# First layer of a four-layer graph network: neighbour sums before the weights, and sixty identity transposes at the start

## The diff under test

The order of the two products in the first layer is exchanged: x is scaled by dis and split without the weights, summed over neighbours with x as the stationary operand (so that the sums come out turned, features on partitions, in two banks a chunk), and the sums are copied, split and multiplied by W0T in split parts. All 16 blocks of adj are loaded for the degrees. The buffers for adjT become 13 slots of a pair (512 KB) and four slots of adj. The order of pairs becomes tile by tile. The weights of the second layer are loaded earlier, and its jobs are reordered. Sixty transposes of the identity into bank 6, which nothing reads, stand at TensorE's start.

```diff
+SLOTS0 = 13
+NATS = 4
...
-        order = [(q, c) for n in range(NC - 1) for q, c in
-                 [(q, n) for q in range(n)] + [(n, c) for c in range(n + 1)]]
-        order += [(NU - 1, c) for c in range(NC - 1)] + [(q, NC - 1) for q in range(NU)]
-        pairs0 = [(UJ * q + 2 * i, c) for q, c in order for i in range(UJ // 2)]
+        NP = NT // 2
+        pairs0 = [(m, c) for m in range(NP - 2) for c in range(NC)]
+        pairs0 += [(NP - 2, 0), (NP - 2, 1), (NP - 1, 0), (NP - 1, 1)]
+        pairs0 += [(m, c) for c in range(2, NC) for m in (NP - 2, NP - 1)]
...
         @parts.sync
...
+            load_natural(0)
+            load_natural(1)
+            load_x(0)
+            load_pair(0)
             sp.dma_start(asa[:, :], T["a_sa"][0, :].rearrange("(k p) -> p k", p=P),
                          allow_slow_non_contiguous=True).then_inc(gw_loaded, 16)
             sp.dma_start(WsaT, weight("W_saT")).then_inc(gw_loaded, 16)
+            load_pair(1)
+            load_pair(2)
+            load_natural(2)
+            load_pair(3)
+            load_natural(3)
+            load_x(1)
+            for m in range(1, NP - 3):
+                load_pair(4 * m)
+                load_pair(4 * m + 1)
+                load_natural(2 * m + 2)
+                load_pair(4 * m + 2)
+                load_natural(2 * m + 3)
+                load_x(m + 1)
+                load_pair(4 * m + 3)
...
         @parts.scalar
...
+            def copy_sums(c):
+                TH, _ = turned_sums(c)
+                act.wait_ge(done0, last_pair[c] + 1)
+                if c == 1:
+                    act.wait_ge(w0_split, 1)
+                    act.wait_ge(w1_split, 2)
+                if c >= 2:
+                    act.wait_ge(rows_out0, 2 * (c - 1))
+                for k in range(DK):
+                    act.activation(TH[:, k, :], PS[:, 2 * c + k, :], ACT.Copy).then_inc(copied_a0, 1)
...
+            copy_sums(2)
+            job_high(act, 0)
+            job_high(act, 1)
+            copy_sums(3)
...
         @parts.tensor
...
             def product(n):
-                t, c = pairs0[n]
+                m, c = pairs0[n]
                 pe.wait_ge(low0, n + 1)
...
-                    for i in range(TC):
-                        cols = slice(i * P, i * P + P)
-                        mh = MH[:, n % PAIRS0, r, cols]
-                        ml = AL[c][:, t + r, cols]
-                        for k, (m, u) in enumerate(((mh, UH), (mh, UL), (ml, UH))):
-                            last = pe.matmul(PS[:, 2 * c + i // 2, (i % 2) * D:(i % 2) * D + D],
-                                             m, u[:, t + r, :],
...
+                    pe.wait_ge(features0, 2 * m + r + 1)
+                    last = tile_product(pe, 2 * m + r, MH[:, n % PAIRS0, r, :], ML0[:, n % SLOTS0, r, :], 2 * c)
                 last.then_inc(done0, 1)
 
+            def rows(c):
+                TH, TL = turned_sums(c)
+                pe.wait_ge(low_a0, DK * (c + 1))
+                for j in range(TC):
+                    last = small_product(pe, PS[:, 2 * c + j // 2, (j % 2) * D:(j % 2) * D + D],
+                                         TH, TL, W0H, W0L, j)
+                    if j % 2:
+                        last.then_inc(rows_out0, 1)
+
             pe.wait_ge(made, 4)
-            pe.wait_ge(w0_loaded, 16)
-            turn_x(0)
-            transform(0)
-            turn_x(1)
-            transform(1)
-            turn_x(2)
...
+            for i in range(60):
+                pe.transpose(PS[:, 6, 0:P], ident[:, :], ident[:, :])
+            product(0)
+            attention_vectors()
+            product(1)
+            product(2)
+            pe.wait_ge(gw_made, 1)
+            for n in range(3, last_pair[1] + 2):
                 product(n)
...
+            pe.wait_ge(w0_split, 1)
+            rows(0)
+            product(last_pair[2])
+            rows(1)
+            product(last_pair[3] - 1)
+            product(last_pair[3])
+            rows(2)
+            prepare_job(pe, 0)
+            prepare_job(pe, 1)
+            rows(3)
+            prepare_job(pe, 2)
+            prepare_job(pe, 3)
+            pe.wait_ge(rows_read0, 3 * TC)
+            prepare_job(pe, 4)
+            prepare_job(pe, 5)
...
         @parts.vector
...
+            low(n + 5)
+            low_sums(0)
+            low(n + 6)
+            low_sums(1)
+            low(n + 7)
+            take_rows(0)
+            row_variances(0)
+            low_sums(2)
+            take_rows(1)
+            normalise_rows(0)
+            row_variances(1)
+            low_sums(3)
+            normalise_rows(1)
+            job_low(v, 0)
+            job_low(v, 1)
+            take_rows(2)
+            row_variances(2)
+            job_low(v, 2)
+            job_low(v, 3)
+            take_rows(3)
+            normalise_rows(2)
+            row_variances(3)
+            job_low(v, 4)
+            job_low(v, 5)
+            normalise_rows(3)
...
-        for kind, some in (("turn", early), ("edge", early), ("turn", last), ("support", early),
-                           ("edge", last), ("support", last)):
+        for kind, some in (("turn", (0, 1)), ("edge", (0,)), ("turn", (2,)), ("edge", (1,)), ("turn", (3,)),
+                           ("edge", (2,)), ("support", (0, 1, 2)), ("edge", (3,)), ("support", (3,))):
...
-        N_EARLY = DK * (NC - 1)
+        N_EARLY = 3 * DK
```

More of the change, by code:

```diff
@@ L215, in graph_kernel @@
         with ExitStack() as lay:
-            AL = [AL0] + [sb(lay, f"AL{c}", [P, NT, CW], F32R) for c in range(1, NC)]
+            sb(lay, "below_ML0", [P, 10 * D + 4 * N])
+            ML0 = sb(lay, "ML0", [P, SLOTS0, 2, CW], F32R)
         with ExitStack() as lay:
-            A = [ring] + [sb(lay, f"A{c}", [P, NT, CW]) for c in range(1, NC)]
+            sb(lay, "below_rows", [P, 10 * D])
+            natural = sb(lay, "natural", [P, NATS, N])
+            A = sb(lay, "A", [P, SLOTS0, 2, CW])
@@ L219, in graph_kernel @@
             MH = sb(lay, "MH0", [P, PAIRS0, 2, CW], F32R)
-            TT = sb(lay, "TT0", [P, 2, CW])
-            W0T = sb(lay, "W0T_sb", [P, DK, D])
+            W0H = sb(lay, "W0H", [P, DK, D], F32R)
+            W0L = sb(lay, "W0L", [P, DK, D], F32R)
             bias0 = sb(lay, "bias0", [P, D])
-            XT0 = A[NC - 1][:, NT - 4:NT - 2, :]
-            WsaT = A[NC - 1][:, NT - 2, :].rearrange("p (k d) -> p k d", k=DK)
-            avec = GW[:, 2:4, :].rearrange("p a d -> p (a d)")
-        order = [(q, c) for n in range(NC - 1) for q, c in
-                 [(q, n) for q in range(n)] + [(n, c) for c in range(n + 1)]]
@@ L238, in graph_kernel @@
[L238 to L247, removed]
@@ L248, in graph_kernel @@
-        xt_out, xt_copied = sem("xt_out"), sem("xt_copied")
-        xw_out, xw_copied = sem("xw_out"), sem("xw_copied")
+        W0T, WsaT = (ring[:, i, :].rearrange("p (k d) -> p k d", k=DK) for i in (10, 11))
+        avec = GW[:, 2:4, :].rearrange("p a d -> p (a d)")
+        NP = NT // 2
+        pairs0 = [(m, c) for m in range(NP - 2) for c in range(NC)]
+        pairs0 += [(NP - 2, 0), (NP - 2, 1), (NP - 1, 0), (NP - 1, 1)]
+        pairs0 += [(m, c) for c in range(2, NC) for m in (NP - 2, NP - 1)]
@@ new lines, in graph_kernel @@
+        last_pair = {c: max(n for n, p in enumerate(pairs0) if p[1] == c) for c in range(NC)}
+        x_loaded = [sem(f"x_loaded{m}") for m in range(NP)]
+        pair_loaded = [sem(f"pair_loaded{i}") for i in range(SLOTS0)]
+        nat_loaded = [sem(f"nat_loaded{i}") for i in range(NATS)]
+        nat_summed = [sem(f"nat_summed{i}") for i in range(NATS)]
+        w0_loaded, w0_high, w0_split = sem("w0_loaded"), sem("w0_high"), sem("w0_split")
+        b0_loaded, gates_loaded = sem("b0_loaded"), sem("gates_loaded")
@@ L259, in xw_bank, with turned_sums @@
[L259 to L276, removed]
+        def turned_sums(c):
+            at = NT - 2 * DK * (c % 2 + 1)
+            return T0[:, at:at + DK, :], T0[:, at + DK:at + 2 * DK, :]
@@ L295, in _, with load_x, load_pair @@
-            load_x(0)
-            sp.dma_start(W0T[:, :, :], weight("W0T")).then_inc(w0_loaded, 16)
+            def load_x(m):
+                t = slice(2 * m, 2 * m + 2)
+                sp.dma_start(X[:, t, :], x_rows[:, t, :]).then_inc(x_loaded[m], 16)
+            def load_pair(n):
+                m, c = pairs0[n]
+                if n >= SLOTS0:
+                    sp.wait_ge(done0, n - SLOTS0 + 1)
+                sp.dma_start(A[:, n % SLOTS0, :, :], adj_halves[m, :, :, c * CW:c * CW + CW])\
+                    .then_inc(pair_loaded[n % SLOTS0], 16)
@@ L307, in _ @@
             sp.dma_start(WsaT, weight("W_saT")).then_inc(gw_loaded, 16)
[L308 to L330, removed]
+            load_pair(1)
[12 more added lines that the diff above has]
+                load_pair(4 * m + 3)
+                if m == 1:
+                    sp.dma_start(bias0[:, :], T["b0"].partition_broadcast(P)).then_inc(b0_loaded, 16)
```

(291 more changed lines are left out.)

80 lines of the change are left out of this document (10 added, 70 removed).

## What the kernel has to compute

```python
def _L0_gnn_ref(x, adj, W, b):
    deg = adj.sum(axis=1)
    dis = (deg + 1e-8) ** (-0.5)
    a_norm = dis[:, None] * adj * dis[None, :]
    h = a_norm @ x
    return h @ W.T + b
x = _layernorm(x + _L0_gnn_ref(x, adj, W, b), axis=-1)
# then L1 (attention by scores x W W' x'), L2 (gates and attention), L3 (adj @ (x W' + b)), each with the residual and the norm
```

## Where the time went without the edit

| | |
|---|---|
| median of 3 runs | 667.31 us (665.64 to 669.24) |
| profiled execution | 667.37 us, span 665.6 us |
| mean granted TensorE clock | 0.996 |
| TensorE busy | 640.3 us, 96% of the span |
| VectorE busy | 555.1 us, 83% |
| ScalarE busy | 395.5 us, 59% |
| GpSimd busy | 130.4 us, 20% |
| HBM read | 84.55 MB |

### One profiled run, no edit

One profiled execution on the slowest core, in us unless ns is written; L12 is line 12 of the kernel. 1 busy time (PEld: TensorE's weight loads), 2 busy tenths in 40 slices (PEclk: granted clock), 3 DMA queues, 4 the chain that ended last, 5 costly groups with the idle time before them and its releaser, 6 DMA issues.

```text
span 665.6 us, 10631 instructions
## 1 busy us (share of the span) xinstructions
PE 640.3 (96%) x4040; PEld 572.9 (86%) x4040; DVE 555.1 (83%) x996; ACT 395.5 (59%) x629; POOL 130.4 (20%) x140
## 2 busy tenths in 40 slices
PE   5899999999999999999998999999999999999996
PEld 4789999988899999999986778888888878888896
DVE  1766679698889899999989999889989987967666
ACT  4639933244555665665789989689678436433320
POOL 0015331144033334344336000000100110100001
PEclk9899999999999999999999999999999999999999
DMA  8999951000312213133232333212212163284501
GB/s 322 383 397 374 385 202 64 1 1 1 127 65 84 107 64 128 66 125 103 88 130 70 96 106 115 96 65 95 86 59 78 65 214 126 81 298 128 190 1 63
DMA packets 38225, 87.32 MB, mean 131 GB/s; under 512 B 3232, under 2 KB 10016, under 8 KB 34592
## 3 DMA queue, kind: packets, MB, share of 16 engines
q1 hardware_dynamic: 38176, 86.65, 37.1%
HBM read 84.55 MB, written 2.10 MB: 130 GB/s over the span
## 4 chain that ended last, share of the span: by engine, by line
PE 73%; DVE 15%; issue 3%; DMA 3%; SPq 2%; ACT 2%; POOL 1%; POOLq 0%; DVEq 0%; ACTq 0%
PE PS L160 18%; PE PS L510 13%; PE PS L871 10%; PE PS L1636 9%; PE PS L840 7%; PE PS L174 7%; PE PS L858 3%; PE PS L1650 3%; DMA X<-x 2%; DVE WL L1053 1%; PE PS L844 1%; DVE Zacc L1804 1%; DVE EL L1742 1%; DMA A<-adj 1%; DVE EM L1734 1%
## 5 line engine op out<-in xcount | busy, mean ns | idle before, releaser
L201 POOL TENSOR_TENSOR rstd<-rstd,mhalf 128x4 f32<-128x4 f32 (+1 forms) x13 | 17.4, 1340 | 329.7 <-DVE rstd L196 329.7
L510 PE MATMUL PS<-UH,MH 128*128 128x256 f32 x256 | 73.6, 288 | 2.6 <-DVE UL L594 2.6
L942 ACT ACTIVATE WH<-PS 128x512 fp32r<-128x512 f32 x64 | 37.7, 595 | 64.5 <-PE PS L858 64.4
L510 PE MATMUL PS<-UL,MH 128*128 128x256 f32 x256 | 73.1, 286 | 0.0
L510 PE MATMUL PS<-UH,AL 128*128 128x256 f32 x256 | 73.0, 285 | 0.0
L1398 ACT ACTIVATE MH<-ring 128x1024 fp32r<-128x1024 f32 x32 | 33.8, 1059 | 50.9 <-PE PS L1636 34.3
L1014 POOL TENSOR_TENSOR row_dots<-X,GW 128x256 f32<-128x256 f32 x64 | 52.7, 857 | 55.8 <-DVE X L1087 41.5
L871 PE MATMUL PS<-UH,WH 128*128 128x256 f32 x192 | 56.0, 292 | 0.3 <-DVE WL L1053 0.3
L160 PE MATMUL PS<-EH,UH 128*128 128x512 f32 x128 | 52.5, 410 | 2.7 <-DVE EL L1742 2.7
L871 PE MATMUL PS<-UH,WL 128*128 128x256 f32 x192 | 54.3, 283 | 0.0
L871 PE MATMUL PS<-UL,WH 128*128 128x256 f32 x192 | 54.3, 283 | 0.0
(11 more groups left out here) (216 smaller groups left out, 2011.4 us busy)
## 6 DMA issues: line engine op xcount, KB each, us to landing
ring<-adjT SPq DMA_DIRECT2D x20, 1024.0 KB, 5.5
ring<-adj SPq DMA_DIRECT2D x16, 1024.0 KB, 4.8
ring<-adjT SPq DMA_DIRECT2D x32, 512.0 KB, 3.6
A<-adj SPq DMA_DIRECT2D x12, 1024.0 KB, 9.7
A<-adjT SPq DMA_DIRECT2D x12, 1024.0 KB, 11.8
X<-x SPq DMA_DIRECT2D x4, 512.0 KB, 11.9
out<-X SPq DMA_DIRECT2D x3, 512.0 KB, 3.5
out<-X SPq DMA_DIRECT2D x2, 256.0 KB, 2.1
```

The source lines that it names most:

```text
L510: last = pe.matmul(PS[:, 2 * c + i // 2, (i % 2) * D:(i % 2) * D + D], m, u[:, t + r, :], start=(t + r == 0 and k == 0 and i % 2 == 0), st ...
L942: act.activation(WH[:, UJ * g:UJ * g + UJ, :].rearrange("p t i -> p (t i)"), PS[:, turn_bank(t, g), :], ACT.Copy).then_inc(turned_high, 1)
```

## Measured

About level: a run takes 0.5% more time than it did.

| | before | after |
|---|---|---|
| median of 8 runs each | 668.32 us | 671.04 us |
| lowest to highest | 665.64 to 669.45 | 670.40 to 672.84 |
| profiled execution, span | 667.37, 665.6 us | 672.46, 670.7 us |
| mean granted TensorE clock of it | 0.996 | 0.991 |
| HBM read | 84.55 MB | 88.74 MB |

The ratio after to before is 1.005, 95% interval 1.0037 to 1.0063: slower, by 2.7 us between the medians and 3.3 us by the ratio.

What follows compares the result with a forecast made beforehand. TensorE, with loads close behind (94 us), was to bound the first layer to 112 us, then mainly VectorE; 5.6, some 17 and 23.1 us more put the mask at about 158 instead of 159.1, rest unchanged: 666 us, 659 to 673.

Steps and rivals of the forecast that it cites:

- The likeliest case: Whole kernel: 666 us, range 659 to 673; within 0.5% had chance 0.42, faster by over 0.5% 0.33, slower 0.25.
- the last product at 112 us: First layer, TensorE: first product at 13 us, attention vectors, products and weight products end near 112 us instead of 130.2.
- The products: First layer's neighbour products: 92 us become 91 (384 at 0.237 us), so the new form by itself saves almost nothing.
- After the last product: From 112 us to the first mask: 5.6, some 17 and 23.1 us, mostly giving back the 18 us gained.
- The first two terms: After the last product: 5.6 us for a weight product, two turns and copies, then some 17 us on VectorE to about 135.
- the third term: Last normalisation to first mask: 20.3 us before, 23.1 with four more low halves; mask at about 158 us instead of 159.1.
- The way to slower: First layer: later loads fall behind 385 GB/s, TensorE starves, its clock falls, weight products start late: about 673 us.

## Afterwards

### Why the prediction was wrong

The main cause of the measured outcome, stated outright: the last neighbour product ended at 121.1 us, where 112 was forecast. It has to follow the last loads and the last features, and these features stood in the engines' queues behind a load that they do not need. So only 9.1 us were gained against before (130.2), and the way from there to the second layer's scores is 14.2 us longer (40.2, before 26.0). Two orders in the engines' queues are each worth about the loss of 2.7 us. With the row sums of the last two blocks of adj put ahead of a pair that is loaded after them, the kernel took 668.53 us against 668.63 us before; with only ScalarE's copies of the last sums put ahead of those for the next layer's turns, 667.33 against 667.56; with both, 665.14 against 667.56. With either one no loss against before is left; with both the kernel is faster than before by 0.27%.

- **The likeliest case.** 666 us was forecast, 1.3 us under the 667.31 then measured; the kernel took 671.04 us against 668.32. The range of 659 to 673 us held it; the direction was wrong. That the range held is in part luck: an error of +9 us up to the last product and one of -4 us behind it have opposite signs.
- **The step that failed: the last product at 112 us.** The sum took TensorE as busy from 13 us to the end (2 us of attention vectors, 91 of products, 6 of weight products) and said of the loads only that they allow this just. Measured were 121.1 us. TensorE's part was near: with 6 MiB less to load the last product ended at 111.2 us and the kernel took 662.62 us. The loads' rate was near too, 400 GB/s against 396. What was left out is what must follow the last loads. The last features were ready at 95.5 us, pair 26 started at 97.2, and from it on six pairs and two weight products were still to come. At 12 matmuls of 0.225 us a pair and 48 of 0.12 that is 22 us, which ends at 119 us, and near 121 with the 3 us at 1.2 GHz. The features' lateness itself could have been read from the kernel: the row sums that they need stand behind a pair that the queue of loads brings after them. With the sums put ahead of that pair the last product ended near 116.6 us; the 5.4 us from there to the 111.2 with fewer loads go with the loads (there the sums stood where they were, and TensorE did not wait for the features). The same order of loads and sums ended it between 118.9 and 121.1 us in four traces, so the order's share is known to about 2 us.
- **The products.** That the new form saves next to nothing in itself was near: 0.225 us a matmul was measured from 40 to 60 us (89 in 20 us), not 0.237, so 86 us and not 91. The 5 us were more than lost again, to 5.9 us of waits after the first product and to the stretches at the lower clock.
- **After the last product: given back, as said, and less than was said.** The forecast had 5.6 us for a weight product, two turns and copies, 17 us of VectorE to the last normalisation, and 23.1 from there to the first mask. Measured were 5.1, 16.1 and 20.7, together 41.9 and not 46. The first two terms, and VectorE as the limit up to the last normalisation, were right; but the 5.6 us were taken as given, and half of them was a matter of order, as the run with ScalarE's copies put first showed (37.7 us from the last product to the scores, not 40.2). In the third term four more low halves were added to VectorE's time, and the trace has TensorE as the limit there, with one more edge product (3.0 us) than before and then the support products.
- **The way to slower** that was named (loads behind 385 GB/s, TensorE starved, its clock lowered, weight products late) is what the trace shows: 374 to 381 GB/s from 84 to 97 us, pauses of 2.88 and 1.75 us, a clock of 0.72 and 0.76 in the stretches that hold them. It was priced at 673 us; 671.04 came. But it is not the loads alone: with the row sums put first the loads ran at 376 to 383 GB/s there and the first pause was as long (2.95 us), the second was gone, and so was the loss.
- **The sixty transposes** were given no term, and none was measured: without them the kernel took 671.19 us.

What stays open: the 10.8 us that are left after the last product with both orders mended (36.8 us, against 26.0 before). Before, three of four chunks were normalised and turned while products of others went on; in the new order all four end with the last loads. That this is the reason is not shown: no run restored the old order.

### What to carry to other kernels

Where loads and the matrix engine are about even, do not compare totals: follow the last load and add all that can only come after it. Then lay the order of the loads beside the order of each engine's queue: an instruction behind one that waits for a later load waits for that load too, though it needs none of it. Work that used to overlap because parts ended at different times becomes serial when a new order lets them all end together; and in such a serial stretch put first on each engine what the next engine waits for.

### What the runs showed of the hardware

- Transposes at the start did not hold TensorE's clock up to the first product in every run. With them, the first product's matmuls stepped 0.43 us apart for 3 us in the changed kernel, after a pause of 2.4 us, and 0.23 us from the first in the run with half of adj, after a pause of 3.25 us, from the same code for TensorE; without them they stepped 0.43 us apart for 5 us. None of it reached the end of the kernel: 671.04 us with the transposes, 671.19 without. The Trainium skill, "TensorE: Matmul & The Clock Gate", section "Wait — 56ns, not 53.3ns?", gives 426.7 ns for 512 columns at the lower clock; the steps of 0.43 us agree. Its 215.7 ns at the higher clock is less than the 225 ns measured here (89 matmuls in 20 us), and the measured step is the one to count with in this kernel.
- The granted clock of a stretch can hide this. In the run without transposes it reads 1.00 from 13 to 20 us, though the first product's matmuls step 0.43 us apart until 18.2 us and only 19 matmuls are recorded there; the changed kernel shows 23 at 0.76, and the run with the copies and the weight product of the last sums put first shows 29 at 1.00, with steps of 0.23 us. TensorE in the three, in this order:

```profile
13.00:20.00 7.00, 6.61 (x19) 1.00 1.03 415
```

```profile
13.00:20.00 7.00, 6.66 (x23) 0.76 1.03 420
```

```profile
13.00:20.00 7.00, 6.58 (x29) 1.00 1.03 416
```

- VectorE slows while GpSimd adds the bias. GpSimd in the changed kernel:

```profile
92.91 6.54 POOL L344 TENSOR_TENSOR X<-X,bias 128x256 f32<-128x256 f32 x6
```

In that time two low halves of features took 1.94 us together (0.87 for the pair at 84.76) and two of pairs 3.42 us (1.23 for one at 87.55, with GpSimd idle). The Trainium skill, "SBUF — State Buffer", section "Who interferes with whom", says that a VectorE instruction with two inputs in SBUF contends with a GpSimd instruction that reads SBUF; this trace agrees, with about 2 us lost just ahead of the last pairs. No run took the overlap away.
